# A gated recurrence beside a mixture of experts: the product of state and z moves from VectorE to GpSimd

**Profile.** The page is one execution under the profiler, slowest core; times in us unless marked ns, Lnnn a source line. Parts: engine busy times, 40 slices in busy tenths (PEclk is TensorE's granted clock), DMA queues, the critical chain, the costliest instruction groups (busy, mean ns, idle before and its releaser), DMA issues. The chain is left out here.

```text
span 1835.2 us, 35940 instructions
## 1 busy us (share of the span) xinstructions
PE 1516.9 (83%) x12785; PEld 1047.0 (57%) x12849; DVE 1172.7 (64%) x2797; ACT 1048.0 (57%) x2388; POOL 576.9 (31%) x600
## 2 busy tenths in 40 slices
PE   5888875999999797999999796205998998997996
PEld 3555553666666454666666453103775676675775
DVE  3566654888888465888888564576766766656312
ACT  3666644888888334888888432335655555553532
POOL 3666655544554123554555122100101000000000
PEclk8999987999999899999999999556998999998998
DMA  2000002000000000000000000200000000000000
GB/s 54 2 2 2 2 2 58 2 2 2 2 2 2 27 1 14 2 2 2 2 2 2 1 0 21 79 1 0 2 1 1 13 1 1 12 1 1 12 1 12
DMA packets 20175, 15.79 MB, mean 9 GB/s; under 512 B 5835, under 2 KB 17310, under 8 KB 19998
## 3 DMA queue, kind: packets, MB, share of 16 engines
q1 hardware_dynamic: 19998, 13.49, 2.6%
HBM read 11.38 MB, written 2.10 MB: 7 GB/s over the span
## 5 line engine op out<-in xcount | busy, mean ns | idle before, releaser
L611 POOL TENSOR_TENSOR lt_t_sin<-lt_raw,lt_rot 128x512 f32<-128x512 f32 x128 | 160.3, 1275 | 301.4 <-ACT lt_raw L823 289.2
L1259 PEld LDWEIGHTS ps<-re_w,re_hid 128*128 128x128 f32 x2048 | 238.4, 193 | 27.6 <-issue 16.6
L1385 ACT ACTIVATE re_hid<-ps,re_b 128x512 f32<-128x512 f32 x256 | 173.2, 676 | 134.3 <-PE ps L1247 134.0
L1247 PE MATMUL ps<-re_xTs,re_w 128*128 128x512 f32 x512 | 240.8, 613 | 8.0 <-ACT re_hid L1385 7.9
L1259 PE MATMUL ps<-re_w,re_hid 128*128 128x128 f32 x2048 | 239.8, 276 | 0.6 <-DVE re_accs L1538 0.6
L1393 ACT ACTIVATE re_add<-re_link 128x8 f32<-128x8 f32 x512 | 108.7, 212 | 119.3 <-DVE re_link L1555 116.6
L1555 DVE TENSOR_TENSOR_SCAN re_link<-re_mul,re_add 128x24 f32<-128x24 f32 x512 | 105.5, 206 | 93.2 <-ACT re_add L1393 67.6
L1538 DVE SCALAR_TENSOR_TENSOR re_accs<-ps,re_wt,re_accs 128x128 f32<-128x128 f32 x256 | 82.9, 345 | 123.0 <-PE ps L1259 112.7
L1247 PEld LDWEIGHTS ps<-re_xTs,re_w 128*128 128x128 f32 x512 | 95.2, 197 | 109.6 <-issue 92.8
L620 POOL TENSOR_TENSOR lt_t_cos<-lt_t_cos,lt_t_sin 128x1024 f32<-128x1024 f32 x64 | 151.7, 2370 | 9.5 <-POOL lt_t_sin L611 0.4
L851 ACT ACTIVATE lt_prob<-lt_prob 128x512 f32<-128x512 f32 x128 | 80.6, 629 | 101.5 <-DVE lt_prob L983 101.5
(11 more groups left out here) (237 smaller groups left out, 3380.6 us busy)
## 6 DMA issues: line engine op xcount, KB each, us to landing
re_w<-L_ffn_W_dram SPq DMA_DIRECT2D x1, 2048.0 KB
out_dram<-X SPq DMA_DIRECT2D x4, 512.0 KB, 3.2
X<-L_attn_x_dram SPq DMA_DIRECT2D x3, 512.0 KB
lt_wqkv<-L_ffn_wqkv_dram SPq DMA_DIRECT2D x2, 768.0 KB, 5.1
lt_w<-L_ffn_w_dram SPq DMA_DIRECT2D x2, 341.0 KB
lt_rot_base<-const_rot_dram SPq DMA_DIRECT2D x1, 512.0 KB
lt_wo<-L_ffn_wo_dram SPq DMA_DIRECT2D x2, 256.0 KB, 5.0
X<-L_attn_x_dram SPq DMA_DIRECT2D x1, 384.0 KB
```

The source lines that it names most:

```text
L611: pool.tensor_tensor(t[:, :, :, to], u[:, :, :, frm], r[:, :, to].unsqueeze(2).to_broadcast([P, 2, LH, half]), ALU.mult)\
L1247: pe.matmul(ps[:, T_U + c, :], w1[:, m % E, P * c:P * c + P], xTs[:, 4 * P * (m // E):4 * P * (m // E) + 4 * P], start=True, stop=True)\
L1259: mm = pe.matmul(ps[:, T_D + m % 2, P * t:P * t + P], hid[:, m % 2, c, P * t:P * t + P], w2[:, m % E, c, :], start=(c == 0), stop=(c == HC ...
L1385: act.activation(hid[:, m % 2, c, :], ps[:, T_U + c, :], ACT.Gelu, bias=b1[:, m % E, c:c + 1])\
```

**Starting point.**

| what | value |
| --- | --- |
| median of three runs | 1836.74 us (1834.6 to 1840.05) |
| the profiled execution | 1837.02 us; span of the profile 1835.2 us |
| busy PE (matmul) | 1516.9 us, 83% |
| busy VectorE (DVE) | 1172.7 us, 64% |
| busy ScalarE (ACT) | 1048.0 us, 57% |
| busy GpSimd (POOL) | 576.9 us, 31% |
| L1555, the scan | 512 times, 206 ns each |
| L1393, the tanh | 512 times, 212 ns each |
| L1557, the product | 512 times, 178 ns each |
| L1385, the GELU | 256 times, 676 ns each |

**Task.**

```python
def step(s, inp):
    c_t, z_t, r_t = inp
    h_tilde = jnp.tanh(c_t + r_t * (u * s))
    s_new = z_t * s + (1.0 - z_t) * h_tilde
    return (s_new, s_new)
...
x = x + _layernorm(_L1_attn_ref(_layernorm(x), ...))   # the recurrence
x = x + _layernorm(_L1_ffn_ref(_layernorm(x), ...))    # the experts
```

**Patch.** The product of the new state and the following z leaves VectorE's step loop and becomes a loop on GpSimd, which waits for each scan (`linked`) and signals `zs_sb` as before. The first product of a block (in `tables`) stays on VectorE. GpSimd's four reciprocal roots for the next block's norms, which stood ahead of everything else in a block, now stand between the products of steps 8, 24, 40 and 56 and those after them.

```diff
-            def before(n):
-                for j in range(2 * GB):
-                    rsqrt(2 * GB * n + j, 4, p_var, p_summed, p_eps, p_rs, p_rstd)
+            def before(n, j):
+                rsqrt(2 * GB * n + j, 4, p_var, p_summed, p_eps, p_rs, p_rstd)
+
+            def carry_states(i, last):
+                for t in range(P):
+                    pool.wait_ge(linked, i * (P + 1) + t + 2)
+                    pool.tensor_tensor(add[:, t + 2, :, S_], link[:, t + 1, :, S_], z[:, t + 1, :], ALU.mult)\
+                        .then_inc(zs_sb, 1)
+                    if not last and t < 64 and t % 16 == 8:
+                        before(i + 1, t // 16)
...
             def time_block(i, first=False, last=False):
-                if not last:
-                    before(i + 1)
+                carry_states(i, last)
                 rsqrt(2 * i, B, var, summed, eps_in, rs, rstd)
...
                     dve.tensor_tensor_scan(row[0], row[1], row[2], 0.0, ALU.mult, ALU.add).then_inc(linked, 1)
-                    dve.wait_ge(linked, i * (P + 1) + t + 2)
-                    dve.tensor_tensor(add[:, t + 2, :, S_], link[:, t + 1, :, S_], z[:, t + 1, :], ALU.mult)\
-                        .then_inc(zs_sb, 1)
```

More of the change, by code:

```diff
@@ L1211, in time_block @@
                     behind_experts(i - 1)
-            before(0)
+            for j in range(2 * GB):
+                before(0, j)
             time_block(0, first=True)
```

**Effect.** The edit cost 0.53% of the run time.

| | before | after |
| --- | --- | --- |
| median | 1835.11 us (20 runs) | 1845.51 us (20 runs) |
| ratio, 95% interval | | 1.0053 (1.0036 to 1.0070) |
| span of the profiled execution | 1835.2 us | 1845.6 us |
| first scan to last scan of the first block | 75.32 us | 85.39 us |
| a plain step of the first block | 0.51 to 0.52 us | 0.59 to 0.60 us |

What follows compares the result with a forecast made beforehand. The step itself was taken to bound the first block, TensorE's expert matmuls the other three. Terms +6 + 4 - 3 - 3 - 1 + 2 = +5 us gave 1842 us, range 1833 to 1853 us.

Steps and rivals of the forecast that it cites:

- Which path sets the step: First block, plain step of 0.51 us: VectorE's product (0.17) hides beside the tanh (0.21); GpSimd's path takes 0.34 against 0.28.
- The hand-overs: First block, each step: 0.07 us into GpSimd and 0.07 back, lengthening the step by about 0.05 us, +6 us over 128.
- a slower hand-over: GpSimd's hand-overs in the step: slower ones would cost more than summed, so the range leans upward, 1833 to 1853 us.
- The roots in GpSimd's order: First block: four reciprocal roots between products on GpSimd each delay a step by about 1 us, +4 us.
- VectorE's freed time in the first block: Where VectorE has long work behind the scan, the product's 0.17 us is saved in about 16 steps, -3 us.
- The later blocks: Three blocks with experts: earlier first GELUs -3 us, TensorE's remaining waits -1, roots stalling the chain in two blocks about +2.
- strongest other way: Product fully hidden under the tanh, most of TensorE's 7.9 us waits removed: about 1830 us; faster by over 0.3% given 0.14.

**Why the prediction was right, and where its terms were off.**

**The cause of the outcome.** The kernel became slower by 10.4 us (1835.1 to 1845.5, ratio 1.0053) because the step of the recurrence's first block, which runs without experts beside it, became longer: 0.08 us more in each plain step and about 0.9 us more in the four steps behind which GpSimd makes a reciprocal root. Its 128 scans took 75.3 us before and 85.4 after. With that block's products back on VectorE the kernel took as long as before (0.9998, 0.9979 to 1.0017); with GpSimd's product in that block alone the loss was all there (1.0048, 1.0030 to 1.0066).

**Which path sets the step: right.** The prediction said that VectorE's product (0.17 us) lay hidden beside ScalarE's tanh (0.21 us), so that taking it off VectorE frees nothing there, and that GpSimd's path would be longer than the tanh's. The trace after shows the scan waiting for GpSimd, after the tanh is done. Making each of that block's products twice on GpSimd lengthened the scans by 34.0 us: each plain step took 0.88 us instead of 0.60, longer by the full 0.28 us from one product's start to the next, so the path has no slack there.

**The hand-overs: too small.** The forecast took 0.07 us into GpSimd, 0.20 for the product and 0.07 back, 0.34 us against 0.28 for the tanh, and put that at 0.05 us more per step, +6 us. The two were not counted alike: the 0.34 begins at the end of the scan, the 0.28 at the start of the tanh, which is 0.03 later; counted alike, the forecast's own hand-overs give about 0.03 us. Measured in the mean of 24 plain steps: 0.08, 0.21 and 0.10 for GpSimd's path, where the tanh before had 0.03, 0.21 and 0.06. The operation is no slower than the tanh; the hand-overs are 0.09 us longer in sum, and the step went from 0.51 or 0.52 to 0.59 or 0.60. 98 plain gaps add 8.0 us instead of the 6 foreseen for 128. That a slower hand-over would cost more than the sum, the prediction had named as its risk.

**The roots in GpSimd's order: right.** About 1 us each, 4 us, was forecast; the four steps that hold them grew by 0.89 each, 3.6 us. With these roots left out of GpSimd's queue (VectorE made an addition and a multiplication in their place) each of the four became a plain step again, 0.81 us shorter, and the scans took 82.6 us instead of 85.4, so the roots are the smaller part.

**VectorE's freed time in the first block: -3 us was forecast, -1.8 measured.** About sixteen steps with long VectorE work were to save 0.17 each. There are fourteen. The eight with a reduction in the step saved 0.22 each, 1.8 us. The six that hold the scaling or the addition of the norms came out 0.03 us longer than before. There the operation reads two inputs over 128x512 elements in SBUF, and GpSimd's product, begun beside it, took 0.57 us instead of 0.21 and ended behind it. The page "SBUF — State Buffer" of the Trainium skill, section "Who interferes with whom", states that a VectorE instruction with two SBUF inputs contends with a GpSimd instruction that reads SBUF, the later one being held until the first has finished, and that one with at most one SBUF input outside the two-port modes does not. This case's trace agrees: 31 products of 0.57 us, all beside operations with two SBUF inputs, and none beside 25 reductions, which have one input, or 129 weighted sums, which read one of two from PSUM. No run here changed VectorE's operation, so this rests on the traces.

**The later blocks: -2 us in sum was forecast, +0.5 measured.** The prediction's shorter VectorE queue was to bring the first GELUs of each block forward by 1 us and to save 1 us of TensorE's other waits, with 2 us given back by the roots. VectorE's queue did become shorter, by 20 to 23 us of work in a block, and nothing came of it: the three blocks changed by +0.46, -0.38 and +0.43 us, and TensorE's waits for GELUs stayed at 7.7 us (7.9 before). A routing step (the step beside which VectorE chooses the experts), where VectorE was to save the product's time, takes 0.95 us against 0.93 before: beside its comparisons and maskings, with two SBUF inputs each, GpSimd's product takes 0.57 us, and the scan waits for it. Beyond those steps TensorE's matmuls set the pace: of the chain of work that ended last, they are 87% from 1305 us to the end of the first such block. The +0.5 is from one pair of traces; with GpSimd's product in these three blocks alone the kernel's time resolves no more than 3 to 4 us (0.9979 to 1.0017).

**The sum.** The forecast of 1842 us had the direction and a range (1833 to 1853) that holds the time, but half the size: +5 against +10.4. The difference is 2 us in the plain steps (8.0 instead of 6), about 1 us of savings in the first block and some 2.5 us in the later ones that did not come; the roots, at 3.6 instead of 4, took little of it back. So what failed is the saving in the later blocks, and the plain step was sized too small; that the time lies in the range is owed to its width. Its strongest other way, the product fully hidden under the tanh, did not happen in the first block at any plain step.

**What to carry to other kernels.**

In a recurrence of short steps, count the hand-overs, not the operations: a product that ran hidden on the engine which needs it became the longest path when it went to an engine that computes it in 0.21 us, as long as the tanh, because the two crossings took 0.18 us instead of the tanh's 0.09. Before moving work off an engine, find the stretch in which that engine's time is on the path, and see what its other operations there do to the engine that takes the work over. Work that stands in the same in-order queue as a step's operation, like the roots here, is paid by the step even though the step does not need its result.

**What the runs showed of the hardware that was not expected.**

A small GpSimd product with operands in SBUF stretched from 0.21 to 0.57 us when it began beside a VectorE operation with two large SBUF inputs, and ended 0.06 us behind it. GpSimd's power of 128x4 elements was longer in such a place before the change: 1.01 us in the first block beside the small operations of a step, 1.43 us in the routing of the second and third block, where it began while VectorE ran an addition with two inputs over 128x512 elements.

In the kernel with the doubled product, the first product has a recorded length of 0.20 us, but the second, which waits for it, starts 0.28 us after it. The page "Perfetto Trace Analysis" of the Trainium skill, section "GPSIMD Engine Instruction", advises to time GpSimd's instructions by the distance of their starts rather than by the recorded length. This case's trace agrees: the distance, in which the wait for the first product is contained, and not the length, was what the step grew by.
